# A three-layer interaction network: squares turned in slot 9 instead of slot 3, and GpSimd additions over two tiles at once

**Profile.** The page is one execution under the profiler, slowest core; times in us unless marked ns, Lnnn a source line. Parts: engine busy times, 40 slices in busy tenths (PEclk is TensorE's granted clock), DMA queues, the critical chain, the costliest instruction groups (busy, mean ns, idle before and its releaser), DMA issues.

```text
span 726.2 us, 10405 instructions
## 1 busy us (share of the span) xinstructions
PE 655.0 (90%) x2792; PEld 489.2 (67%) x2792; DVE 486.4 (67%) x1513; ACT 395.5 (54%) x1319; POOL 534.1 (74%) x547
## 2 busy tenths in 40 slices
PE   0589959898998999999998999999998999999997
PEld 0267637576675777777775767777776777777777
DVE  3478648666685767766785866767676676767560
ACT  2056617475564647474564746555574655656560
POOL 6789938969696887877787786877789675565650
PEclk9999979999999999999999999999998999999999
DMA  6543821221212121211222122131212212000000
GB/s 198 130 123 88 268 74 47 69 59 28 86 30 86 41 76 49 68 58 20 82 41 76 47 69 58 22 95 28 75 47 69 58 17 95 19 1 6 0 1 1
DMA packets 76942, 45.46 MB, mean 63 GB/s; under 512 B 57665, under 2 KB 60609, under 8 KB 76627
## 3 DMA queue, kind: packets, MB, share of 16 engines
q1 hardware_dynamic: 71762, 43.51, 21.1%
q0 software_dynamic: 5120, 1.29, 2.5%
HBM read 41.49 MB, written 1.97 MB: 60 GB/s over the span
## 4 chain that ended last, share of the span: by engine, by line
PE 50%; POOL 16%; DMA 12%; SPq 10%; DVE 6%; issue 5%; ACT 1%; DVEq 0%; POOLq 0%
PE l_ps L564 11%; PE l_ps L566 10%; PE l_ps L565 10%; PE l_ps L549 8%; POOL e_g L272 6%; POOL scaled L293 5%; DVE xd L449 5%; DMA e_dram<-e_g 4%; DMA e_g<-in_table,idx_all 4%; SPq L201 4%; PE g_ps L577 3%; SPq L204 3%; DMA tq<-e_dram 3%; PE z_ps L585 3%; POOL scaled L295 3%
## 5 line engine op out<-in xcount | busy, mean ns | idle before, releaser
L355 ACT ACTIVATE scaled<-l_ps,ebd 128x128 f32<-128x128 f32 x1216 | 332.4, 385 | 265.6 <-PE l_ps L566 245.3
L449 DVE SCALAR_TENSOR_TENSOR xd<-l_ps,ebd,xd 128x128 f32<-128x128 f32 x1216 | 348.9, 344 | 142.2 <-PE l_ps L566 137.7
L564 PE MATMUL l_ps<-w1h,x1h 128*128 128x512 f32 (+1 forms) x640 | 322.6, 504 | 39.5 <-DVE xd L449 37.2
L293 POOL TENSOR_TENSOR scaled<-scaled 128x512 f32<-128x512 f32 x192 | 243.1, 1288 | 133.7 <-ACT scaled L355 133.3
L565 PE MATMUL l_ps<-w1l,x1h 128*128 128x512 f32 (+1 forms) x640 | 250.7, 392 | 0.0
L566 PE MATMUL l_ps<-w1h,x1l 128*128 128x512 f32 (+1 forms) x640 | 250.7, 392 | 0.0
L564 PEld LDWEIGHTS l_ps<-w1h,x1h 128*128 128x128 f32 x640 | 122.3, 191 | 98.3 <-DVE xd L449 44.4
L272 POOL DMA_INDIRECT e_g<-in_table,idx_all x160 | 155.9, 975 | 32.3 <-issue 15.4
L565 PEld LDWEIGHTS l_ps<-w1l,x1h 128*128 128x128 f32 x640 | 123.0, 192 | 42.1 <-issue 25.4
L549 PE MATMUL l_ps<-shifted,w 120*128 120x512 f32 x224 | 121.2, 629 | 27.1 <-DVE shifted L418 27.1
L566 PEld LDWEIGHTS l_ps<-w1h,x1l 128*128 128x128 f32 x640 | 121.8, 190 | 25.2
(11 more groups left out here) (55 smaller groups left out, 179.8 us busy)
## 6 DMA issues: line engine op xcount, KB each, us to landing
shifted<-e_dram SPq DMA_DIRECT2D x112, 240.0 KB
base<-e_dram SPq DMA_DIRECT2D x16, 240.0 KB
e_g<-in_table,idx_all POOLq DMA_INDIRECT x160, 2.5
gs<-in_f SPq DMA_DIRECT2D x1, 2496.0 KB, 11.5
w<-in_f SPq DMA_DIRECT2D x1, 2496.0 KB, 12.5
eblk<-ebd SPq DMA_DIRECT2D x128, 10.0 KB
e_dram<-e_g SPq DMA_DIRECT2D x16, 80.0 KB
tq<-e_dram SPq DMA_DIRECT2D x64, 16.0 KB
```

The source lines that it names most:

```text
L293: nc.gpsimd.tensor_tensor(s[step + 1], s[step], s[step + 1], ALU.add).then_inc(pool_added, 1)
L355: last = nc.scalar.activation(scaled[:, 2 * ja + tt, i * M:(i + 1) * M], l2_ps[:, 2 + tt, i * M:(i + 1) * M], ACT.Copy, scale=ebd[:, gi, t ...
L449: nc.vector.scalar_tensor_tensor(out=acc, in0=y, scalar=e_col, in1=acc, op0=ALU.mult, op1=ALU.add).then_inc(fma_done, 1)
L564: nc.tensor.matmul(y, xh, w1h[:, rows], start=True, stop=False)
```

**Timings so far.**

- Time, median of 3 runs: 727.59 us (727.31 to 729.19)
- Profiled execution, its own time: 727.98 us
- Span of that execution: 726.2 us
- TensorE (PE) busy: 655.0 us, 90%
- GpSimd (POOL) busy: 534.1 us, 74%
- VectorE (DVE) busy: 486.4 us, 67%
- ScalarE (ACT) busy: 395.5 us, 54%
- Mean granted clock of TensorE: 0.978 of full speed

**Task.**

```python
e = jnp.stack([tbl_0[ids[:, 0]], ..., tbl_38[ids[:, 38]]], axis=1)   # 512 x 39 x 16
x0 = xk = e
for W in (f0, f1, f2):                        # W: (39 * g) x 128
    g = xk.shape[1]
    z = jnp.einsum('bfd,bgd->bfgd', x0, xk).reshape(b, 39 * g, 16)
    xk = jnp.einsum('bpd,pm->bmd', z, W)      # b x 128 x 16
    outs.append(xk)
z = jnp.sum(jnp.concatenate(outs, axis=1), axis=-1)
h = jnp.concatenate([z, dense_ctx], axis=1)
h = jnp.maximum(h @ W_top1 + b_top1, 0.0)
h = jnp.maximum(h @ W_top2 + b_top2, 0.0)
y = h @ W_top3
```

**Modification.** The squares of the group two ahead are now turned in slot 9 of every group; before, this was so in the first group, and in the others it was slot 3. GpSimd's additions take both tiles of a pair in one instruction over 2 x 512 (2 x 384, 2 x 256, 2 x 128) elements a partition; before there was one for each tile. The counts of the semaphore `pool_added` follow, so ScalarE and VectorE wait for the joint addition, and a joint addition waits until ScalarE has scaled both tiles. In the last pair of all, the last three additions of the second tile stay with VectorE, as before.

```diff
-ADDS = PAIRS * 2 * (BLOCKS // 2 + 1)
+ADDS = PAIRS * (BLOCKS // 2 + 1)
...
-            def add(G, gi, p, step, tt, alone=False):
-                n = 12 * p + 2 * step + tt
-                if alone:
-                    n = 12 * p + 6 + step - 3 + 1
+            def add(G, gi, p, step, tiles=2):
+
+                n = (BLOCKS // 2 + 1) * p + step
                 if step < 4:
-                    pool.wait_ge(act_scaled, SCALED * G + 10 * p + 2 * (step + 1) + tt + 1)
+                    pool.wait_ge(act_scaled, SCALED * G + 10 * p + 2 * (step + 1) + tiles)
                 if step > 0:
-                    pool.wait_ge(pool_added, ADDS * G + n - 1)
-                s = [scaled[:, 2 * ja + tt, :] for ja in range(5)]
+                    pool.wait_ge(pool_added, ADDS * G + n)
+                s = [scaled[:, 2 * ja:2 * ja + tiles, :] for ja in range(5)]
                 if step < 3:
                     nc.gpsimd.tensor_tensor(s[step + 1], s[step], s[step + 1], ALU.add).then_inc(pool_added, 1)
...
-                            add(G, gi, p, step, 0, last and gi == GROUPS - 1 and p == 1 and step > 3)
-                            if not (last and gi == GROUPS - 1 and p == 1 and step >= 3):
-                                add(G, gi, p, step, 1)
+                            add(G, gi, p, step, 1 if last and gi == GROUPS - 1 and p == 1 and step >= 3 else 2)
...
-                    act.wait_ge(pool_added, ADDS * G + 12 * (p - 1) + 2 * free + tt + 1)
+                    act.wait_ge(pool_added, ADDS * G + (BLOCKS // 2 + 1) * (p - 1) + free + 1)
...
-                dve.wait_ge(pool_added, ADDS * G + (ADDS - 3 if G == NG - 1 and p == 1 else ADDS // 2 * (p + 1)))
+                dve.wait_ge(pool_added, ADDS * G + ADDS // 2 * (p + 1))
...
-                        if two_ahead and s == (9 if G == 0 else 3):
+                        if two_ahead and s == 9:
                             turn_squares(G + 2, (gi + 2) % GROUPS)
...
-            dve.wait_ge(pool_added, ADDS * n + ADDS - 6)
+            dve.wait_ge(pool_added, ADDS * n + ADDS - 3)
```

More of the change, by code:

```diff
@@ L294, in add @@
                 elif step == 3:
-                    nc.gpsimd.tensor_tensor(s[3][:, 0:3 * M], s[3][:, 0:3 * M], s[4][:, 0:3 * M],
+                    nc.gpsimd.tensor_tensor(s[3][:, :, 0:3 * M], s[3][:, :, 0:3 * M], s[4][:, :, 0:3 * M],
                                             ALU.add).then_inc(pool_added, 1)
                 elif step == 4:
-                    nc.gpsimd.tensor_tensor(s[3][:, 0:2 * M], s[3][:, 0:2 * M], s[3][:, 2 * M:4 * M],
+                    nc.gpsimd.tensor_tensor(s[3][:, :, 0:2 * M], s[3][:, :, 0:2 * M], s[3][:, :, 2 * M:4 * M],
                                             ALU.add).then_inc(pool_added, 1)
                 else:
-                    nc.gpsimd.tensor_tensor(xp[:, gi % 2, 2 * p + tt, :], s[3][:, 0:M], s[3][:, M:2 * M],
+                    nc.gpsimd.tensor_tensor(xp[:, gi % 2, 2 * p:2 * p + tiles, :], s[3][:, :, 0:M], s[3][:, :, M:2 * M],
                                             ALU.add).then_inc(pool_added, 1)
```

**Effect.** The kernel now needs 4.7% less time.

The changed kernel takes 692.81 us (692.50 to 694.38) where the kernel before took 727.45 us: a ratio of 0.953, 95% interval 0.950 to 0.956. The profiled execution has a span of 690.7 us, against 726.2.

A forecast was written before the change was run, and what follows sets the result against it. TensorE was taken to bound the kernel's middle, waiting for VectorE, which the late squares held up. 727.6 - 35 (waits) - 10 (clock) + 6 (slot 9) + 1 (tail) = 689.6, stated as 689 us, range 677 to 708.

The forecast's parts named there:

- The main cause: Slot 3: VectorE stands 37.6 us before the transposes until the squares land, and TensorE pays, waiting 37.2 us for VectorE.
- The transfers: Loads of the next squares: triggered by the store of the gathered fields, not the previous turn, so they should not move.
- TensorE's waits: TensorE waiting for VectorE's products to free PSUM banks, 37.2 us in 27 waits: 35 us taken away.
- TensorE's clock: TensorE runs slow after each wait, clock 0.98 over 620 us, 12 us lost: 10 counted as gain.
- The cost in slot 9: Slot 9 already holds VectorE's reduction; TensorE may wait about 0.5 us there for the transposes in 13 groups: 6 us.
- GpSimd, forecast to save 2.4 us a group: GpSimd's additions: about 200 ns of each is fixed, so twelve fewer save 2.4 of a group's 32.5 us.
- the joint additions' later start: Paired additions wait for ScalarE's second tile, about 1.1 us later; per pair this delay should vanish in slack.
- The tail: Very end of the kernel: the paired additions' delay costs perhaps 1 us.
- GpSimd as the next limit: Eight additions a group each start 1.1 us later, unhidden; group again 40.9 us, kernel 729 us; slower given 0.03.

**Why the prediction was right, and which of its terms were off.**

The prediction was 689 us, and 692.81 us was measured. The main cause is as it was told: the squares landed after VectorE had come to them, VectorE's next products waited behind the transposes, and TensorE waited for those products. VectorE stood still for 37.6 us in front of the transposes of slot 3, and with the transposes in slot 9 that is 1.3 us; TensorE's wait for VectorE went from 37.2 to 12.6 us. Three runs bear it out. With the later slot alone, and GpSimd's additions left as they were, the kernel has a span of 690.8 us, the same as with the whole change (690.7; 726.2 before). With the whole change but the transposes only one slot later, in slot 4, 8.7 us of waiting for the squares are left and the span is 698.3 us. With the transposes left in slot 3, the additions left separate and the gathers issued earlier, so that the squares land sooner, the span is 706.2 us and all such waits but one in the prologue and the longest are gone (10.0 us, in a group whose fields SyncE stores late behind other transfers). And in the two groups of the kernel before in which the squares had landed in time, TensorE waits 0.69 us behind slot 3, no more than in the same groups of the changed kernel. So it is the lateness of the data and not the place of the transposes that cost the time.

**The transfers, forecast not to move with the transposes.** They did not. In the groups 2 to 13 (counted from 0) the last load of the squares is issued 13.8 to 14.8 us after a group's first product in the kernel before and 14.0 to 15.3 us after it in the changed one, where VectorE comes to them 36 to 40 us after it.

**TensorE's waits, forecast 35 us less, measured 24.6 us less.** This term was mis-sized. I took VectorE's 37.6 us and TensorE's 37.2 us for one and the same, and so nearly all of TensorE's wait for gain. They are not the same: TensorE still waits 12.6 us for VectorE in the changed kernel, 0.7 us at most at a time, though no squares are late; 0.45 to 0.69 us of it stand behind slot 3 of every group but the first. And a part of VectorE's wait fell into time in which TensorE still had matmuls to do. The two totals were close by chance; the single waits show it: in one group VectorE waited 2.25 us for the squares and TensorE 1.40 us, in the next 1.57 and 0.71 us.

**TensorE's clock, forecast 10 us of gain, measured 11.1 us.** The forecast had a slow stretch behind every wait; the size came out, but only the long waits have one. The same 2792 matmuls took 655.0 us of busy time before and 643.9 us now. The windows behind five of TensorE's waits in the kernel before show where the clock was low; the waits were 9.90, 1.40, 3.34, 1.64 and 2.80 us long, in this order, and the granted clock is the third number from the end:

```profile
core 0: us, PE busy (x) PEld busy (x) DVE busy (x) ACT busy (x) POOL busy (x), PEclk, DMA share, GB/s
99.00:105.00 6.00, 5.95 (x14) 4.08 (x15) 3.70 (x11) 0.30 (x2) 0.00 (x0) 0.57 0.28 105
264.00:268.00 4.00, 3.79 (x17) 2.86 (x18) 3.23 (x12) 0.30 (x2) 3.83 (x5) 1.00 0.58 183
391.10:395.00 3.90, 3.81 (x9) 2.70 (x10) 2.09 (x8) 0.00 (x0) 3.56 (x5) 0.59 0.51 170
432.50:440.00 7.50, 7.45 (x31) 5.49 (x32) 4.94 (x16) 2.80 (x9) 5.74 (x8) 1.00 0.37 113
558.90:563.00 4.10, 4.08 (x9) 2.81 (x9) 2.29 (x8) 0.00 (x0) 3.77 (x6) 0.50 0.51 172
```

Behind the three long waits TensorE ran at half of its clock, the lower of its two levels (1.2 and 2.4 GHz), for most of the next 4 to 6 us; behind the two short ones the clock stayed whole. At the lower level a matmul of 512 columns starts 0.43 us after the one before it, at the upper one 0.23 us. The Trainium skill describes this in "TensorE: Matmul & The Clock Gate", section "HAM oscillation — how this bites in real kernels": in a kernel whose TensorE waits long for data again and again, each such wait is paid for a second time, in a slow start of the matmuls behind it. The trace agrees for the three long waits: with TensorE's idle time 24.4 us shorter, the same matmuls took 11.1 us less.

**The cost in slot 9, forecast 6 us because TensorE would wait there for the transposes, measured none.** TensorE's wait there, where VectorE does its reduction and now the transposes too, is 0.24 to 0.27 us in the groups that have one, before and after. I had added the transposes' time to an engine that had room for it: VectorE is busy 71% of the span.

**GpSimd, forecast to save 2.4 us a group off the path.** That it is off the path is right, the size is not. Its busy time fell by 534.1 - 508.5 = 25.6 us, or 1.6 us in each of 16 groups. I took a fixed 0.2 us for each of twelve additions; but two separate additions of 512 elements in a row took 2.53 us together, and the joint one takes 2.39 us, so joining two saves 0.14 us. Nothing of it reaches the end. The forecast also let the joint additions' later start vanish in slack, which holds only with the transposes in slot 9. The joint additions alone, with the transposes back in slot 3, made the kernel slower, 1.012 (1.009 to 1.016) of the time before. By the traces, the last gather was issued 0.39 to 0.65 us later there in each of the eleven groups that wait for squares (in one of them 4.54 us after the group's first product and not 3.90 us), so the squares landed later, and TensorE's waits for VectorE rose from 37.2 to 43.9 us. In slot 9 that lateness costs nothing: 690.7 us of span with joint additions, 690.8 with separate ones.

**The tail, forecast 1 us longer by the later joint additions, measured none.** From TensorE's last wait for VectorE in the slots to the end there are 42.2 us before (684.01 to 726.2) and 42.2 us after (648.51 to 690.7).

So the sum came within 4 us partly by luck, because its terms erred in opposite ways: 10.4 us too much gain from the waits, against costs of 6 us in slot 9 and 1 us at the tail that did not come and 1 us too little gain from the clock. The way in which it could have failed, GpSimd as the next limit, did not come about: even with separate additions it had 96.9 us of waits for ScalarE left when the groups ran at their new length.

**What to carry to other kernels.**

An instruction that waits for a DMA in the middle of an in-order engine's work holds up everything behind it; if its result is needed only much later, put it where the data has surely landed, and read from the trace how many slots that is. When the time of a wait is turned into a gain, take the bottleneck's own wait, less the waits that will remain there in any case, and add the slow clock behind each long one. Before merging two instructions, look for what is issued behind them: here the merged additions saved 0.14 us for each two and, with the squares still on the path, cost 1.2%, by the traces because the gathers behind them went out later.

**What the runs showed of the hardware.**

VectorE's join of `xd` and `xp`, both in SBUF, takes 0.41 to 0.48 us with no addition of GpSimd beside it. It takes longer when it begins during one, unless that is about to end. Two places from the timelines, first the changed kernel, then the kernel with the earlier gathers (start, us):

```profile
358.47 2.40 POOL L292 TENSOR_TENSOR scaled<-scaled 128x1024 f32<-128x1024 f32 x1
...
360.09 1.06 DVE L454 TENSOR_TENSOR xd<-xd,xp 128x256 f32<-128x256 f32 x1
```

```profile
153.83 2.53 POOL L293 TENSOR_TENSOR scaled<-scaled 128x512 f32<-128x512 f32 x2
154.36 2.29 DVE L457 TENSOR_TENSOR xd<-xd,xp 128x256 f32<-128x256 f32 x1
```

In the first the join ends at 361.15, 0.28 us after the end of the addition at 360.87; in the second at 156.65, 0.29 us after the second of two additions in a row, although the first of them had ended in between. In the traces of all six kernels 73 joins take more than 0.5 us, and each of them ends 0.28 to 0.30 us after the end of an addition. The 32 joins took 13.6 us in the kernel before and 20.7 us in the changed one, with its longer additions; it cost the changed kernel no time, as with separate additions the joins took 13.6 us again and the span was 690.8 us against 690.7. That the additions hold the joins up is read from these times and was not isolated by a run of its own. The Trainium skill has it in "SBUF — State Buffer", section "Who interferes with whom": a VectorE instruction with two inputs in SBUF and a GpSimd instruction that reads SBUF share an interface that goes to one of them for its whole instruction. The traces agree, with 0.42 us alone and 1.06 and 2.29 us at the two places shown.
